# Queries of a linear-attention layer computed feature-major, with the query weights as the stationary operand

## The edit

The query weights become the stationary operand and the tokens stream, so the queries come out feature-major and `qtr` and its eviction `q_feat` go. Tile 0 and every tile from 5 on are computed 128 columns at a time (64 matmuls in place of 16 for a tile); tiles 1 to 4 together, 512 columns in one matmul. The queries of tiles 1 to 5 are now read where they were put, by `at_mm` and `q_decay`, so the fetch `x_late(n)` into that place waits for `at_mm(n, 3)` and `q_decay(n)` in place of `qtr(n)`.

```diff
--- before.py
+++ after.py
@@ -33,7 +33,7 @@
 SEMS = ["c_const", "c_small", "c_tab", "x15_in", "c_pre0", "c_pre1", "c_pre2",
         "x_in", "o0_out", "o1_out", "o2_out", "v_init", "v_wo",
         "p_gk", "a_sp1", "v_sp", "p_gc", "v_gs", "a_dec", "p_gcb", "a_eq", "v_dm", "a_d", "v_dd",
-        "p_q", "a_q", "p_k", "v_k", "p_qt", "a_qt", "p_kt", "a_kt", "v_kd", "v_qs",
+        "p_q", "a_q", "p_k", "v_k", "p_kt", "a_kt", "v_kd", "v_qs",
         "p_v", "v_v", "p_g", "a_g", "p_at", "v_at", "p_o", "a_rms", "v_og", "p_s", "v_s",
         "p_oga", "a_oga", "p_ogb", "a_ogb", "p_wo", "v_res", "a_sq", "v_var", "a_rstd", "v_xp",
         "p_xpt", "v_xpt", "p_rt", "a_lg", "v_mx", "a_ex", "v_m12", "p_pre", "v_rk", "v_pos", "d_xr", "v_yp", "g_oh", "p_tk", "v_tk", "v_sel", "p_sel",
@@ -218,22 +218,33 @@
             return slice(c * w, (c + 1) * w)
 
         def q_count(n, i):
-            return i * NPRE + n + 1 if n < NPRE else 2 * n + i + 1
+            if n >= NPRE:
+                return 2 * n + i + 1
+            return i * NPRE + (1 if n == 0 else NPRE)
+
+        def qg_count(f):
+            return (f // 4) * NPRE + f % 4 + 2
 
         def q_bank(n, i):
             return PAH[(q_count(n, i) - 1) % 2] if n < NPRE else PAH[1]
 
+        def k_count(n, i):
+            return i * NPRE + n + 1 if n < NPRE else 2 * n + i + 1
+
         def k_bank(n, i):
-            return PAH[(q_count(n, i) - 1) % 2]
+            return PAH[(k_count(n, i) - 1) % 2]
 
         def v_bank(n, c):
             return PAH[0] if n >= NPRE and c == 3 else PAH[c % 2]
 
         def q_place(n):
-            return xpt[:, cs(4 + 2 * n, 1024)] if 0 < n < NPRE else q2
+            return xpt[:, cs(4 + 2 * n, 1024)] if 0 < n < NPRE else qT
 
         def k_place(n):
             return xpt[:, cs(5 + 2 * n, 1024)] if 0 < n < NPRE else kr
+
+        XG4 = xpt[:, 1024:5120].rearrange("p (t n) -> p t n", n=1024)
+        QG4 = xpt[:, 6144:14336].rearrange("p (t n) -> p t n", n=2048)
 
         def x_chunk(n, c):
             return xpt[:, n * 1024 + c * 128:n * 1024 + c * 128 + 128]
@@ -313,7 +324,8 @@
                             in_=bout_h[ee:ee + 1, :].broadcast_to([128, 1024])).then_inc(s["c_tab"], 16)
 
             def x_late(n):
-                e.wait_ge(s["p_qt"], n + 1)
+                e.wait_ge(s["p_at"], 4 * n + 4)
+                e.wait_ge(s["v_qs"], n + 1)
                 e.wait_ge(s["p_kt"], n + 1)
                 e.wait_ge(s["v_kd"], n + 1)
                 x_feat(4 + 2 * n)
@@ -447,6 +459,13 @@
                                  start=(c == 0), stop=(c == 7))
                 return i
 
+            def q_feat(dst, x_of, f):
+                base = (f // 4) * 4096 + (f % 4) * 128
+                for c in range(8):
+                    i = e.matmul(dst, W1[:, base + c * 512:base + c * 512 + 128], x_of(c),
+                                 start=(c == 0), stop=(c == 7))
+                return i
+
             def q(n, i):
                 if n < NPRE and q_count(n, i) > 2:
                     e.wait_ge(s["a_q"], q_count(n, i) - 2)
@@ -454,13 +473,20 @@
                     e.wait_ge(s["v_v"], 4 * n + 2)
                 elif n >= NPRE:
                     e.wait_ge(s["a_q"], 2 * n + 1)
-                chunk(q_bank(n, i), n, W1, i * 4096).then_inc(s["p_q"], 1)
+                for f in range(4):
+                    j = q_feat(q_bank(n, i)[:, cs(f)], lambda c: x_chunk(n, c), 4 * i + f)
+                j.then_inc(s["p_q"], 1)
+
+            def q_group(f):
+                e.wait_ge(s["a_q"], max(qg_count(f) - 2, 1))
+                q_feat(PAH[(qg_count(f) - 1) % 2].rearrange("p (t n) -> p t n", n=128),
+                       lambda c: XG4[:, :, cs(c)], f).then_inc(s["p_q"], 1)
 
             def k(n, i):
-                if n < NPRE and q_count(n, i) <= 2:
-                    e.wait_ge(s["a_q"], 2 * NPRE - 2 + q_count(n, i))
+                if n < NPRE and k_count(n, i) <= 2:
+                    e.wait_ge(s["a_q"], 2 * NPRE - 2 + k_count(n, i))
                 elif n < NPRE:
-                    e.wait_ge(s["v_k"], q_count(n, i) - 2)
+                    e.wait_ge(s["v_k"], k_count(n, i) - 2)
                 elif i == 0:
                     e.wait_ge(s["v_v"], 4 * n + 4)
                 else:
@@ -491,12 +517,6 @@
                     e.wait_ge(s["a_g"], 4 * n + c - 1)
                 chunk(PAH[c % 2], n, W2, c * 4096).then_inc(s["p_g"], 1)
 
-            def qtr(n):
-                e.wait_ge(s["a_q"], 2 * max(n + 1, NPRE))
-                if n > 0:
-                    e.wait_ge(s["v_s"], 4 * n)
-                tr8(PBT[0], q_place(n), 0).then_inc(s["p_qt"], 1)
-
             def ktr(n):
                 e.wait_ge(s["v_k"], 2 * max(n + 1, NPRE))
                 if n > 0:
@@ -507,12 +527,13 @@
                 if h > 0:
                     e.wait_ge(s["v_at"], 4 * t + h)
                 else:
-                    e.wait_ge(s["a_qt"], t + 1)
+                    e.wait_ge(s["a_q"], 2 * max(t + 1, NPRE))
                     e.wait_ge(s["a_kt"], t + 1)
                     if t > 0:
                         e.wait_ge(s["a_ogb"], t)
-                e.matmul(T1f[:, 0:128], kT[:, cs(2 * h)], qT[:, cs(2 * h)], start=True, stop=False)
-                e.matmul(T1f[:, 0:128], kT[:, cs(2 * h + 1)], qT[:, cs(2 * h + 1)], start=False,
+                qT_t = q_place(t)
+                e.matmul(T1f[:, 0:128], kT[:, cs(2 * h)], qT_t[:, cs(2 * h)], start=True, stop=False)
+                e.matmul(T1f[:, 0:128], kT[:, cs(2 * h + 1)], qT_t[:, cs(2 * h + 1)], start=False,
                          stop=True).then_inc(s["p_at"], 1)
 
             def o_mm(t, h):
@@ -615,26 +636,30 @@
 
             e.wait_ge(s["xb0"], 16)
             e.wait_ge(s["c_wq0"], 16)
-            for n in range(NPRE):
-                if n > 0:
-                    e.wait_ge(s[f"xb{n}"], 16)
-                q(n, 0)
+            q(0, 0)
+            for n in range(1, 5):
+                e.wait_ge(s[f"xb{n}"], 16)
+            for f in range(4):
+                q_group(f)
+            e.wait_ge(s["xb5"], 16)
+            q(5, 0)
             e.wait_ge(s["c_small"], 48)
             e.wait_ge(s["v_init"], 1)
             gk(0)
             e.wait_ge(s["c_wq1"], 16)
-            for n in range(NPRE // 2):
-                q(n, 1)
+            q(0, 1)
+            q_group(4)
+            q_group(5)
             e.wait_ge(s["c_const"], 128)
             gc(0)
-            for n in range(NPRE // 2, NPRE):
-                q(n, 1)
+            q_group(6)
+            q_group(7)
+            q(5, 1)
             gcb(0)
             for i in range(2):
                 e.wait_ge(s[f"c_wk{i}"], 16)
                 for n in range(NPRE):
                     k(n, i)
-            qtr(0)
             ktr(0)
             for c in range(4):
                 v(0, c)
@@ -688,7 +713,6 @@
                     k(n, 1)
                 ogb(t)
                 if n < NT:
-                    qtr(n)
                     g(n, 0)
                     g(n, 1)
                     ktr(n)
@@ -799,16 +823,15 @@
             def q_out(n, i):
                 e.wait_ge(s["p_q"], q_count(n, i))
                 if n >= NPRE:
-                    e.wait_ge(s["p_qt"], n)
-                    e.wait_ge(s["p_rt"], n - 2)
-                e.activation(q_place(n)[:, cs(i, 512)], q_bank(n, i), AF.Copy).then_inc(s["a_q"], 1)
-
-            def q_feat(n):
-                e.wait_ge(s["p_qt"], n + 1)
-                if n > 0:
                     e.wait_ge(s["p_at"], 4 * n)
                     e.wait_ge(s["v_qs"], n)
-                e.activation(qT, PBT[0], AF.Copy).then_inc(s["a_qt"], 1)
+                e.activation(q_place(n)[:, cs(i, 512)], q_bank(n, i), AF.Copy).then_inc(s["a_q"], 1)
+
+            def qg_out(f):
+                e.wait_ge(s["p_q"], qg_count(f))
+                e.activation(QG4[:, :, cs(f)],
+                             PAH[(qg_count(f) - 1) % 2].rearrange("p (t n) -> p t n", n=128),
+                             AF.Copy).then_inc(s["a_q"], 1)
 
             def k_feat(n):
                 e.wait_ge(s["p_kt"], n + 1)
@@ -871,17 +894,20 @@
                 e.activation(ex8[:, :], mx8[:, :], AF.Exp, bias=nmx[:, 0:1],
                              accum_out=sm[:, 0:1]).then_inc(s["a_ex"], 1)
 
-            for n in range(NPRE):
-                q_out(n, 0)
+            q_out(0, 0)
+            for f in range(4):
+                qg_out(f)
+            q_out(5, 0)
             softplus(0)
-            for n in range(NPRE // 2):
-                q_out(n, 1)
+            q_out(0, 1)
+            qg_out(4)
+            qg_out(5)
             decays(0)
-            for n in range(NPRE // 2, NPRE):
-                q_out(n, 1)
+            qg_out(6)
+            qg_out(7)
+            q_out(5, 1)
             rowdecay(0)
             pairdecay(0)
-            q_feat(0)
             k_feat(0)
             for c in range(4):
                 silu(0, c)
@@ -908,7 +934,6 @@
```

(8 more changed lines are left out.)

## The program it belongs to

```python
def gla(x, Wq, Wk, Wv, Wg, Wgk, bgk, Wo, gnorm_w):   # 4 heads, dk 256, dv 512
    q, k, v = x @ Wq, x @ Wk, x @ Wv                 # (2048,1024) (2048,1024) (2048,2048)
    gk = log_sigmoid(x @ Wgk + bgk) / 16
    # per head and chunk of tokens, gc the running sum of gk in the chunk:
    A = (q * dk**-0.5) @ k.T * tril(exp(gc_t - gc_s))
    o = A @ v + (q * exp(gc)) @ S
    S = exp(gc_last) * S + (k * exp(gc_last - gc)).T @ v
    o = rmsnorm(o) * gnorm_w * silu(x @ Wg)
    return o @ Wo
def moe(x):                                          # 8 experts, top 2 of a softmax router
    return sum_of_two(gate * (gelu(x @ w_in[e] + b_in[e]) @ w_out[e] + b_out[e]))
x = layernorm(x + gla(x)); out = layernorm(x + moe(x))
```

## Where the time went without the edit

| | |
|---|---|
| time, median of 3 runs (lowest to highest) | 1141.33 us (1136.78 to 1142.22) |
| the profiled execution: its time; span of its slowest core | 1138.72 us; 1137.2 us |
| spans of the eight cores | 1114.4 to 1137.2 us |
| TensorE busy over the span | 933.6 us (82%) |
| TensorE busy, 200 to 626 us (the loop) | 407.8 of 426 us, granted clock 1.00 |
| TensorE busy, 85 to 114 us | 19.5 of 29 us, granted clock 0.67 |
| eight 512-column matmuls starting at 106.11 us; at 110.97 us | 3.57 us; 1.89 us |
| last waits of TensorE for weights (`wg`), ending at | 75.3, 82.0, 88.5 and 94.4 us |
| DMA share of the 16 engines, first 17 of 40 slices | 0.9 or more |

### One profiled run, no edit

The page is one execution under the profiler, slowest core; times in us unless marked ns, Lnnn a source line. Parts: engine busy times, 40 slices in busy tenths (PEclk is TensorE's granted clock), DMA queues, the critical chain, the costliest instruction groups (busy, mean ns, idle before and its releaser), DMA issues.

```text
span 1137.2 us, 18580 instructions; the slowest of 8 cores (1114.4 to 1137.2 us)
## 1 busy us (share of the span) xinstructions
PE 933.6 (82%) x5570; PEld 474.5 (42%) x5570; DVE 558.3 (49%) x1386; ACT 436.4 (38%) x865; POOL 267.6 (24%) x316
## 2 busy tenths in 40 slices
PE   4976999899999999999999962799969997996200
PEld 1432444444555455455545521355535553552100
DVE  1222766675556655665565554243324332341486
ACT  1212565554454554455444530222212221221276
POOL 6000221213201110111011114243324332221471
PEclk9996999999999999999999975899989998998755
DMA  9999999999999999971000656132792247119495
GB/s 137 171 179 173 121 133 119 138 122 126 125 129 115 129 128 127 125 98 29 29 6 25 189 200 212 47 94 75 227 375 71 69 136 308 48 38 320 133 298 210
DMA packets 49279, 157.28 MB, mean 138 GB/s; under 512 B 14304, under 2 KB 14560, under 8 KB 46624
## 3 DMA queue, kind: packets, MB, share of 16 engines
q0 software_dynamic: 34640, 110.43, 56.0%
q1 hardware_dynamic: 14544, 45.67, 12.1%
HBM read 342.98 MB, written 60.56 MB: 355 GB/s over the span
## 4 chain that ended last, share of the span: by engine, by line
PE 62%; DMA 12%; DVE 7%; issue 6%; ACT 5%; DVEq 3%; another core or an unknown queue 2%; ACTq 2%; POOL 1%; POOLq 0%; SPq 0%
PE PA L446 23%; PE PA L561 6%; DMA BIG<-wit,WORK 5%; PE PC L758 5%; PE PD L759 5%; DMA WORK<-x 4%; PE T L414 3%; PE PA L734 3%; PE PA L736 3%; PE PB L734 3%; PE PB L736 3%; DMA BIG<-wq 2%; DVEq L974 1%; PE T L440 1%
## 5 line engine op out<-in xcount | busy, mean ns | idle before, releaser
L446 PE MATMUL PA<-BIG,xptm 128*128 128x512 bf16 x1536 | 362.6, 386 | 30.6 <-DMA BIG<-wq 17.5
L446 PEld LDWEIGHTS PA<-BIG,xptm 128*128 128x128 bf16 x1536 | 148.5, 100 | 195.8 <-issue 44.7
L561 PE MATMUL PA<-BIG,WORK 128*128 128x512 bf16 x512 | 123.0, 385 | 0.0
L758 PE MATMUL PC<-BIG,WORK 128*128 128x512 bf16 x312 | 118.2, 379 | 1.4 <-ACT WORK L934 1.4
L759 PE MATMUL PD<-BIG,WORK 128*128 128x512 bf16 x312 | 118.2, 379 | 0.0
L930 ACT ACTIVATE WORK<-WORK 128x1024 bf16<-128x1024 f32 x39 | 41.2, 1057 | 181.4 <-DVE WORK L1310 169.8
L348 POOL TENSOR_SCALAR WORK<-iota_s,pk 128x128 bf16<-128x128 bf16 x32 | 19.6, 612 | 385.6 <-DVE pk L1126 384.7
L365 POOL DMA_INDIRECT BIG<-wot,WORK x39 | 38.6, 990 | 199.4 <-DVE WORK L1325 198.6
L734 PE MATMUL PA<-BIG,WORK 128*128 128x512 bf16 x160 | 64.6, 404 | 20.3 <-DMA BIG<-wit,WORK 20.3
L1324 DVE TENSOR_TENSOR WORK<-PC,BIG 128x512 bf16<-128x512 f32 x39 | 27.0, 692 | 86.5 <-PE PD L759 82.9
L934 ACT ACTIVATE WORK<-T 128x1024 bf16<-128x1024 bf16 x39 | 39.9, 1024 | 76.0 <-PE T L414 76.0
(11 more groups left out here) (219 smaller groups left out, 1576.9 us busy)
## 6 DMA issues: line engine op xcount, KB each, us to landing
wit<-win POOLq DMA_DIRECT2D x8, 2048.0 KB, 118.5
wot<-wout POOLq DMA_DIRECT2D x8, 2048.0 KB, 135.2
yrow<-WORK SPq DMA_DIRECT2D x39, 256.0 KB
out<-BIG SPq DMA_DIRECT2D x16, 512.0 KB
WORK<-x SPq DMA_DIRECT2D x15, 512.0 KB, 13.7
BIG<-wit SPq DMA_DIRECT2D x3, 2304.0 KB, 12.4
BIG<-wot SPq DMA_DIRECT2D x3, 2304.0 KB, 18.7
xptm<-xt POOLq DMA_DIRECT2D x16, 256.0 KB, 48.5
```

The source lines that it names most:

```text
L446: i = e.matmul(dst, x_chunk(n, c), W[:, base + cs(c, 512).start:base + cs(c, 512).stop], start=(c == 0), stop=(c == 7))
L561: i = e.matmul(PAH[half], ogT[:, cs(cc)], W3[:, cc * 1024 + half * 512:cc * 1024 + half * 512 + 512], start=(cc == 0), stop=(cc == 15))
L758: e.matmul(PC[:, :], hc, wout_of(j, c * 1024, 512), start=(c == 0), stop=(c == 7))
```

## Timing with the edit

The kernel now needs 2.9% more time.

The changed kernel is slower: ratio to the kernel before 1.029, 95% interval 1.0235 to 1.0345, which on 1141.33 us is about 1174 us. The two runs that this rests on took 1170.22 and 1172.28 us, 29 to 31 us above that median, and the profiled one of them is the first, with a span of 1168.7 us. Slow runs, in which the cores of one die show a lower clock (1267.09 and 1270.42 us) or which lie over 1.5% above the fastest (1187.78 us, cause not known), are left out of every ratio here, and so the median over all five runs, 1187.78 us, is not used.

A forecast was written before the change was run, and what follows sets the result against it. The prediction took TensorE to set the loop's pace (busy 407.8 of 426 us) and summed 1141 - 8 (query form) + 30 (stalls) - 3 (VectorE waits) + 8 (lower clock) = 1168 us, range 1157 to 1177.

The forecast's parts named there:

- Four pauses of 8.1 us: Ahead of tok_mm in iterations 2 to 5, TensorE stands 8.1 us where it stood 0.47: +7.6 us, four times, +30 us.
- The work on GpSimd: From the fetch's release on, GpSimd issues the fetch and table DMAs, 3.65 us, then makes the one-hot rows, 4.15 us.
- The hand-overs: Passing between TensorE and GpSimd around the late fetch and one-hot rows adds about 0.3 us to each stall.
- Later waits on VectorE vanish: In each of iterations 2 to 5 about 0.7 us of later waits on VectorE vanishes, -3 us.
- Half clock behind each pause: After each TensorE stall a lower clock, some 6 us at half speed, costs about 2 us, +8 us.
- The saving of the query form: In the loop, transposes and their wait saved, less the cost of narrow matmuls, alone give -8 us.
- The pace of the narrow matmuls: A tile's queries as 64 narrow matmuls take 3.6 us against about 3.45 for sixteen wide, 1.5 us over ten tiles.
- The saving in the later iterations: Eight query transposes a tile take 0.45 us, saved in each of 15 iterations, 6.7 us, before the narrow matmuls' cost.
- The step that failed: For tiles 1 to 5 the transposes' 0.60 us wait for the state update also goes, 3.0 us more saved.
- The first tiles gain and cost nothing: Before 94.4 us TensorE waits for weights, so the first tiles' regrouped queries change nothing there.

## Looking back

### Why the prediction was right, and where its terms were off

**The main cause.** The changed kernel is slower by 2.9% because a fetch on GpSimd was tied to a later event. The queries of tiles 1 to 5 are now read in the place where the next input tiles belong, so the fetch into that place waits for the last score matmul of the tile. GpSimd takes its work in order, and behind the fetch stand the one-hot rows that TensorE needs right after that score matmul. In iterations 2 to 5 TensorE stood 9.05, 8.96, 8.94 and 8.94 us where it had stood 0.5 to 0.7. With that wait put into the old kernel alone the time rose by 3.05% (interval 2.1 to 4.0) and the four pauses were 35.8 us in sum against 35.9. With the one-hot rows made ahead of the fetch in the changed kernel the pauses were gone and two runs took 1132.9 and 1137.3 us, against 1139.9 for the kernel before. All of the loss arises between iteration 1 and iteration 5: that stretch takes 177.11 us in place of 139.62, 37.5 more, and the same stretch of the changed kernel with the one-hot rows made first takes 138.49.

**Four pauses of 8.1 us, +30 us net of the old wait: right in kind, too small.** They are 35.9 us in sum, less the 2.5 us that stood there before, so +33.4. The work on GpSimd was sized right (7.8 us, from 173.63 to 181.43). The hand-overs were not: 0.3 us was allowed, and they took 0.74 us from the end of the score matmul, which is modelled in this profile, to the start of the fetch (172.89 to 173.63) and 0.52 us from the last one-hot row to TensorE (181.43 to 181.95), 1.3 us together.

**Later waits on VectorE vanish, -3 us: held.** Behind a pause the matmuls of the next tile's decays (`gcb`) no longer wait for VectorE: that wait had been 0.66, 0.66, 0.66 and 0.94 us in iterations 2 to 5, 2.9 in sum, and none of the four is left.

**Half clock behind each pause, +8 us: the sum held within about a microsecond, in part by luck.** The granted clock was 0.51 from 182 to 186 us and 0.50 from 224.4 to 228, half of 2.4 GHz. The four spells last from about 3.4 to 5.9 us, 18 us in sum (worked out from the granted clock); half of each is lost, some 2 to 3 us, about 9 us for the four. The forecast took some 6 us at half speed to cost about 2 us each time. That sum does not come out: 6 us at half speed lose 3, and four of them 12. The spells were shorter than 6 us on average, 4.5, and so the 2 us came out nearly right. The Trainium skill, "TensorE: Matmul & The Clock Gate", section "What's actually happening", says that the clock is gated to half, 1.2 of 2.4 GHz, when the engine has been idle, and that activity releases it. The trace agrees with it: half clock behind every one of the four pauses of about 9 us, and full clock again a few microseconds after TensorE had taken up its work.

**The saving of the query form, -8 us: right in sign, too large.** By the router matmuls of iteration 13 the changed kernel with the rows first is 4.3 us ahead of the kernel before, and at the first expert matmul 4.0. Against the old kernel with its one-hot rows first, which has the same order on GpSimd, it is 4.3 and 5.0 us ahead. Each of these is one execution, and kernels of the old form start iteration 1 up to 2.4 us apart. Of the 4.3 us against the kernel before, 1.25 are there at iteration 1, 1.1 come up to iteration 5 and 1.9 up to iteration 13. Three steps went into the 8.

- The pace of the narrow matmuls was right. In the changed kernel the two halves of a tile's queries take 509.33 to 511.12 and 513.28 to 515.07 us, 3.58 for 64, against the 3.6 forecast:

```profile
509.33 1.95 PE L465 MATMUL PA<-xptm,BIG 128*128 128x128 bf16 x32
511.12 0.38 PE L563 MATMUL PB<-WORK 128*128 128x512 bf16 x1
...
513.28 1.95 PE L465 MATMUL PA<-xptm,BIG 128*128 128x128 bf16 x32
515.07 0.61 PE L426 MATMUL T<-idbf_s,WORK 128*128 128x128 bf16 x8
```

  The Trainium skill, "TensorE: Matmul & The Clock Gate", section "Back-to-back issue gap", gives about 81 ns for a sustained pair of load and 128-column matmul. Here the pair takes 56 ns (3.58 us over 64), so the measurement goes against that figure and decides.
- The saving in the later iterations was nearly right. From iteration 5 to 13 the loop is 1.94 us shorter (304.66 in place of 306.60), 0.24 us an iteration, where 0.30 was forecast: 0.45 us of transposes less 0.15 us for the narrow matmuls.
- The step that failed is that the first five iterations would gain both the transposes' 0.45 us and the 0.60 us wait in front of them, 5 us over the five. With the one-hot rows first, only 1.1 us of 4.2 shows from iteration 1 to 5 against the kernel before, and none against the old kernel with the one-hot rows first (138.49 against 138.21). The wait came back elsewhere in the iteration. VectorE's first step of the residual waits for the tile's input from DRAM, the state update stands behind it, and TensorE's `s_mm` (L563) behind that. The timeline of the changed kernel with the rows first, iteration 3:

```profile
200.60 0.69 DVE L1080 SCALAR_TENSOR_TENSOR WORK<-PA,WORK 128x512 f32<-128x512 f32 x1 [2.61 <-DMA WORK<-x]
...
202.76 0.38 PE L563 MATMUL PB<-WORK 128*128 128x512 bf16 x1 [1.35 <-DVE BIG L1070]
```

  The kernel before, the same place:

```profile
201.95 0.69 DVE L1055 SCALAR_TENSOR_TENSOR WORK<-PA,WORK 128x512 f32<-128x512 f32 x1 [1.80 <-DMA WORK<-x]
...
204.11 0.38 PE L542 MATMUL PB<-WORK 128*128 128x512 bf16 x1 [0.56 <-DVE BIG L1045]
```

  Between 125 and 300 us VectorE waited 8.7 us for that input (5.3 in the kernel before, 2.7 in the old kernel with the one-hot rows first), and TensorE 3.3 us at `s_mm` (1.1 and 0.6). A TensorE that comes sooner finds the same transfer not yet landed, while the DMA engines are full (share 0.99 or more in each part of that stretch). That the transfer is what sets this stretch is read from the waits; no run took it away.

**The first tiles gain and cost nothing: right to within a microsecond.** In the changed kernel TensorE starts its queries with a new wait of 2.51 us for input tiles and is later by some 4 us until 75 us, and the last gate projection of tile 0, held by its weights, starts at 95.01 us against 94.44.

**The sum.** +33.4 for the pauses, -2.9, about +9 for the clock, and about -4 for what is left of the query form give about +35 us; the first expert matmul starts 33.5 us later, and the time is about 33 us longer by the ratio and 29 to 31 us by the two runs. The forecast of 1168 us had +30 - 3 + 8 - 8 = +27. Two errors, pauses 3 us too short in sum and a saving 4 us too large, point the same way, and the upper end of the range, 1177 us, lies 3 us above the 1174 of the ratio.

### What to carry to other kernels

When a buffer is given a second life, look at who waits for its release and at what else stands behind that wait on the same in-order engine: a prefetch that is early enough for its own consumer can still delay small work queued behind it that TensorE needs at once. Put the urgent small work ahead of the patient fetch; in this kernel that reorder costs nothing (ratio 0.9984). A pause costs more than its length, here some 2 us of half clock for 9 us of standing still, and of a saving on the busy engine little was kept in the iterations where, by the waits, a transfer came next.

### What the runs showed of the hardware that was not expected

The hand-over from TensorE to GpSimd took 0.74 us from the modelled end of the matmul, in the changed kernel (172.89 to 173.63 us) and with the late fetch alone in the old one (176.45 to 177.19). The one from GpSimd to TensorE took 0.52 us (181.43 to 181.95) and 0.36 us (184.98 to 185.34). Two such crossings in a row cost over 1 us and belong into a sum of this kind.

Narrow matmuls with a weight load of their own keep pace: 64 of 128 columns took 3.58 us where 16 of 512 columns take 3.45, 4% more for four times as many instructions.
